# Heads' stage: head and value projections issued behind a pair of value products

## The chip, the core and the metric

The kernel runs on one core of a Trainium2 chip as one program. The core's engines that matter here are TensorE (PE in the rows, its weight loads PEld), ScalarE (ACT), VectorE (DVE) and GpSimd (POOL). Each works through its own list of instructions in order and waits for the others by semaphores. The metric is the device time of one execution in microseconds (us). Before the change it is 4941.12 us, the median of 3 runs (4938.6 to 4942.31).

## The reference

The program is four pairs of a graph layer and an expert layer over 4096 nodes of 128 features, each with a layer norm ahead and a residual behind. The change lies in the second expert layer, a causal attention over heads:

```
sx  = x @ hl_w + hl_b                       # per head, 32 wide  (head projection)
q, k, v = sx @ wq[e], sx @ wk, sx @ wv      # 4 heads, 4 query sets e per head
att = softmax(q @ k.T * sqrt(32) + causal)  # 4096 x 4096 per head and query set
out = att @ v                               # then a gated mix over e, a norm, a small MLP
```

Attention therefore takes 16 causal softmaxes over 4096 positions, in 32-bit accuracy: the 16-bit operands are split in a high and a low part, and stacked to 96 rows.

## The kernel before

All layers run one after the other. In the heads' stage the 4096 positions are 8 groups of 512 per head; a unit is one head, one group of queries and one query set, 128 units in all, and two units are done together (a window). A function, `Schedule` (L1668), writes out by hand one list of events, and every engine walks through this list in its own order-preserving loop in `heads_stage` (L1797). The events, with the lines at which TensorE issues them:

- X (L1835): head projection of a group, one 32-bit product, 128 rows by 96 columns, 512 wide. ScalarE copies it out twice (L1976, L1977), GpSimd makes the low part (L2057).
- Q (L1842): a query or key product, 16-bit, 96 by 96, 512 wide. ScalarE copies it out twice (L1984, L1987), GpSimd makes the low part (L2064).
- V (L1848): value projection, four 32-bit products from 32 rows. VectorE copies it out three times (L2193 to L2195).
- M (L1860, on the diagonal also L1863): scores of 128 queries by 512 keys for the row maximum, which VectorE takes (L2202). T (L1871) turns the maxima round; ScalarE copies them (L1992).
- E (L1886, on the diagonal also L1889): a step's two score products, keys by queries, 16-bit; ScalarE takes the exponential of each (L2002).
- A (L1902): value products of a step, 32-bit, 64 columns wide, two units side by side. They use the exponentials of a step some steps back, and are issued for two steps at once: a pair of value products.
- O (L1911), G (L1919), H (L1928): what comes out of a window is turned back, normed and gated. Ahead of O, ScalarE copies the sums out (L2009), behind it VectorE works on them (L2215, L2218, L2221).

The PSUM banks are shared out so: three for E in turn, so that a score product waits for the exponential of the third one before it (`exped`, L1884); four in a ring for X, Q, V, M, T, O, G, H and the later ones, so that each of these waits until the one four places ahead of it has been read (`ring_wait`); one for A.

A step of the list is: E, maxima up to one short of a goal, one piece (an X, Q or V out of the list `coming`, or nothing), then in every second step the pair A A with what hangs on it (`_close`), then one more maximum. The goal runs ahead of E, by 22 blocks at the start and up to 84 later. Blocks of a group may be issued only when its four query products stand in the list (`projected`). The pieces of a coming group are put in with gaps; X, three empty steps, then Q (keys) and V.

Of the kernel before, what the change touches and what calls it, by code (L numbers as in the profile page):

```python
# [34 lines left out]
class Core:  # L35


    def __init__(self, nc, ctx):
        self.nc, self.ctx, self.n, self.sems = nc, ctx, 0, []
        self.x = self.keep("x_nat", [P, T, D])  # L40
        self.xn = self.keep("x_normed", [P, T, D])
        self.xT = self.keep("x_normedT", [P, N])
        self.ident = self.keep("ident", [P, P])
        self.ident16 = self.keep("ident16", [P, P], FP16)
        self.deg = self.keep("deg", [P, T])
        self.banks = ctx.enter_context(nc.psum_tensor("banks", [P, 8, GW], FP32))
        self.psum = [self.banks[:, i, :] for i in range(8)]
# [1530 lines left out]
DELAY = 4  # L1578
# [89 lines left out]
class Schedule:  # L1668


    def __init__(self):
        turns = [g for i in range(G // 2) for g in (G - 1 - i, i)]
        self.order = [n * G + (turns[i] if n else i) for n in range(HEADS) for i in range(G)]
        self.place = {st: p for p, st in enumerate(self.order)}
        self.units = [(st // G, st % G, e) for st in self.order for e in range(QS)]
        blocks = [("M", u, r, c) for u, (n, sg, e) in enumerate(self.units) for r in range(GT) for c in range(sg + 1)]
        ends = {}
        for i, x in enumerate(blocks):
            ends[x[1]] = i + 1
        ev, waiting, k, m, turned, projected = [], [], 0, 0, 0, 0  # L1680
        self.late, self.mixing, self.owed = [], [], None

        def keys(st, gap):
            return [("X", st)] + [None] * gap + [("Q", st, QS), ("V", st)]

        def queries(p):
            return [("Q", self.order[p], e) for e in range(QS)] if p < STEPS else []

        keys_in = {0: [2, 3], 1: [4, 5], 2: [6, 7]}
        for n in range(1, HEADS):  # L1690
            for i in range(G):
                p = 3 + i // 3 if n == 1 else (n - 1) * G + 2 + i // 4 * 2
                keys_in.setdefault(p, []).append(n * G + i)

        def maxima(upto):

            nonlocal m, turned
            while m < min(upto, len(blocks)) and blocks[m][1] // QS < projected:
                ev.append(blocks[m])
                m += 1  # L1700
                if turned < len(self.units) and m >= min(ends[turned] + TURN_LAG, len(blocks)):
                    ev.append(("T", turned))
                    turned += 1

        for p in range(2):
            ev.extend(keys(p, 0) + queries(p))
        projected = 2
        coming = []
        maxima(FIRST_LEAD)
        for w in range(len(self.units) // 2):  # L1710
            n, sg, e = self.units[2 * w]
            if e == 0:
                p = w // 2
                wanted = [keys(st, 3) for st in keys_in.get(p, [])]
                if p < 2:
                    coming += wanted[0] + queries(p + 2) + wanted[1]
                else:
                    steps = 2 * GT * (sg + 1)
                    pieces = queries(p + 2) + [x for piece in wanted for x in piece]
                    for i, piece in enumerate(pieces):  # L1720
                        coming += [piece] + [None] * (min(steps // len(pieces), 3) - 1 if pieces else 0)
            for j in range(GT * (sg + 1)):
                if j == 0:
                    maxima(ends[2 * w + 1])
                    while turned <= 2 * w + 1:
                        ev.append(("T", turned))
                        turned += 1
                ev.append(("E", w, j, k))
                waiting.append(("A", w, j, k))
                k += 1  # L1730
                goal = 2 * k + min(FULL_LEAD, FIRST_LEAD + k)
                maxima(goal - 1)
                if coming:
                    piece = coming.pop(0)
                    if piece is not None:
                        ev.append(piece)
                        projected += piece[0] == "Q" and piece[2] == QS - 1
                if len(waiting) > DELAY + 1:
                    self._close(ev, waiting.pop(0), waiting.pop(0))
                maxima(goal)  # L1740
        while waiting:
            self._close(ev, waiting.pop(0), waiting.pop(0))
        if self.owed is not None:
            self._turn_back(ev)
        while self.late or self.mixing:
            self._pop(ev, self.late or self.mixing)
        self.events = ev

        self.users = [x for x in ev if x[0] in "MTOGHXQVPRSUW"]
        self.turn = {x: i for i, x in enumerate(self.users)}  # L1750
        self.rank = {}
        seen = dict.fromkeys("MTOGHXQVPRSUW", 0)
        for x in self.users:
            seen[x[0]] += 1
            self.rank[x] = seen[x[0]]

        self.needed = [max([self.rank["Q", st, e] for e in range(QS)] +
                           [self.rank["Q", k, QS] for k in range(st // G * G, st + 1)]) for st in self.order]

        self.dve_events = list(ev)  # L1760
        for i in range(len(ev) - 1):
            if ev[i][0] in "OVSW" and ev[i + 1][0] == "M":
                self.dve_events[i:i + 2] = [ev[i + 1], ev[i]]
# [663 lines left out]
```

## Time and profile before

| | us |
|---|---|
| median of 3 runs | 4941.12 |
| profiled execution, its own time | 4940.99 |
| its span | 4939.2 |
| heads' stage within it | about 1120 to 3580 |
| TensorE busy, whole span | 4381.8 (89%) |
| VectorE busy | 3384.9 (69%) |
| ScalarE busy | 2893.2 (59%) |
| GpSimd busy | 1143.9 (23%) |

The page sums up one profiled execution. Busy shares are means over stages with different limits; in the heads' stage, half of the whole time, TensorE is busy in nearly every slice. A timeline row gives the start, the length, the engine, the line, the names of what is written and read, and in brackets how long the engine sat idle ahead of it and who ended that. Rows of equal instructions are merged (x8). A 32-bit product shows as two instructions. The length of a TensorE instruction holds its way through the array too, so a stream is read from start to start.

### The profile page before, as it was taken

What the parts mean: (1) busy time and instruction counts of PE and PEld (TensorE: products, weight loads), DVE (VectorE), ACT (ScalarE), POOL (GpSimd) and SP (SyncE); (2) the same over time, 40 slices, a digit from 0 to 9 for tenths busy, and PEclk for the clock granted to TensorE, in tenths of its full rate; (3) what the DMA queues carried; (4) which work ended last, traced back from release to release, by engine and by line L of the source; (5) the groups of instructions that cost most, each with busy time, mean ns of one, the idle gap of its engine ahead of it and who ended that gap; (6) DMA issues with size and microseconds to landing.
All of it is one profiled execution on the core that took longest, in us unless ns stands there. A gap on an engine that the chain in (4) does not pass through costs nothing. (4 is left out here: it accounts for less than half of the span.)

```text
span 4939.2 us, 81875 instructions
## 1 busy us (share of the span) xinstructions
PE 4381.8 (89%) x29008; PEld 2565.3 (52%) x29008; DVE 3384.9 (69%) x5380; ACT 2893.2 (59%) x4648; POOL 1143.9 (23%) x1999
## 2 busy tenths in 40 slices
PE   7778879967999999999999999999768879686998
PEld 3677668863433333333334333333368866574665
DVE  8885669975766666666666666666289977885454
ACT  6654457755665656666666666655355655555554
POOL 6201000013422113232133211444300000004555
PEclk9998989988999999999999999999889999898999
DMA  2670124420000000000000000000044410680000
GB/s 94 231 262 5 41 96 170 170 72 1 1 1 1 1 1 1 1 1 1 1 1 1 1 1 1 1 1 1 1 173 167 161 56 0 230 315 35 1 0 17
DMA packets 33695, 285.88 MB, mean 58 GB/s; under 512 B 5989, under 2 KB 14069, under 8 KB 16810
## 3 DMA queue, kind: packets, MB, share of 16 engines
q1 hardware_dynamic: 33450, 282.82, 15.5%
q8 instruction: 129, 2.11, 0.2%
q14 instruction: 116, 0.95, 0.1%
HBM read 280.71 MB, written 2.10 MB: 57 GB/s over the span
## 5 line engine op out<-in xcount | busy, mean ns | idle before, releaser
L2202 DVE TENSOR_REDUCE l1f_pm<-banks 128x1 f32<-128x512 f32 (+3 forms) x2304 | 1376.5, 642 | 695.7 <-PE banks L1860 404.6
L2002 ACT ACTIVATE l1f_PT<-banks 128x512 f32<-128x512 f32 (+3 forms) x2304 | 1135.8, 564 | 776.6 <-PE banks L1886 583.1
L1902 PE MATMUL banks<-l1f_PT,l1f_V 128*64 128x512 f32 (+3 forms) x4608 | 1036.4, 571 | 0.0
L1860 PE MATMUL banks<-l1f_kT,l1f_qT 96*128 96x512 f16 (+3 forms) x2304 | 771.5, 366 | 41.6 <-DVE l1f_at L2218 27.0
L1886 PE MATMUL banks<-l1f_qT,l1f_kT 99*128 99x512 f16 (+3 forms) x2304 | 687.6, 364 | 22.5 <-ACT l1f_PT L2002 20.2
L1902 PEld LDWEIGHTS banks<-l1f_PT,l1f_V 128*64 128x64 f32 x4608 | 280.0, 136 | 496.5 <-issue 247.6
L1860 PEld LDWEIGHTS banks<-l1f_kT,l1f_qT 96*128 96x128 f16 x2304 | 222.3, 98 | 510.7 <-DVE l1f_pm L2202 192.2
L1886 PEld LDWEIGHTS banks<-l1f_qT,l1f_kT 99*128 99x128 f16 x2304 | 215.2, 98 | 259.2 <-ACT l1f_PT L2002 144.6
L1449 PE MATMUL banks<-l2g_R,l2a_PT 128*128 128x129 f32 x2048 | 257.6, 279 | 31.3 <-ACT l2a_PT L1380 27.8
L1449 PEld LDWEIGHTS banks<-l2g_R,l2a_PT 128*128 128x128 f32 x2048 | 240.8, 192 | 44.7 <-ACT l2a_PT L1380 38.4
L1449 PE MATMUL banks<-l1g_R,l1a_PT 128*128 128x129 f32 x2048 | 253.3, 277 | 11.6 <-PE banks L1434 9.1
L693 POOL TENSOR_TENSOR l3e_halves<-l3e_hid,l3e_halves 128x512 f16<-128x512 f32 (+1 forms) x192 | 220.9, 1155 | 176.5 <-ACT l3e_halves L605 162.3
L2064 POOL TENSOR_TENSOR l1f_qT<-l1f_rest,l1f_qT 32x512 f16<-32x512 f32 x128 | 147.2, 1150 | 449.4 <-ACT l1f_rest L1987 445.1
L1449 PEld LDWEIGHTS banks<-l1g_R,l1a_PT 128*128 128x128 f32 x2048 | 239.0, 191 | 21.1 <-issue 16.3
L713 DVE SCALAR_TENSOR_TENSOR l3e_hid<-banks,l3e_sil 128x512 f32<-128x512 f32 (+1 forms) x192 | 132.4, 690 | 131.9 <-ACT l3e_sil L663 131.8
L663 ACT ACTIVATE l3e_sil<-banks 128x512 f32<-128x512 f32 (+1 forms) x192 | 114.1, 594 | 171.4 <-PE banks L285 171.4
L971 PE MATMUL banks<-l0a_Rs,l0a_high 128*128 128x258 f16 x1024 | 178.3, 276 | 38.9 <-DVE l0a_low L995 38.9
L971 PE MATMUL banks<-l3a_Rs,l3a_high 128*128 128x256 f16 x1024 | 175.4, 274 | 38.1 <-DVE l3a_low L995 38.1
L224 PE MATMUL banks<-ident,x_normed 128*128 128x128 f32 x256 | 44.9, 358 | 167.9 <-DVE x_normed L193 167.9
L1380 ACT ACTIVATE l2a_PT<-banks 128x1024 f32<-128x1024 f32 x128 | 128.5, 1019 | 108.1 <-PE banks L1434 100.9
L2070 POOL TENSOR_TENSOR l1f_m<-l1f_nm,l1f_zero 128x4 f16<-128x4 f32 x128 | 27.6, 215 | 695.2 <-DVEq L2207 690.2
L1380 ACT ACTIVATE l1a_PT<-banks 128x1024 f32<-128x1024 f32 x128 | 129.5, 1018 | 91.3 <-PE banks L1434 91.2
(449 smaller groups left out, 7919.1 us busy)
## 6 DMA issues: line engine op xcount, KB each, us to landing
l0a_tiles<-adjT_dram SPq DMA_DIRECT2D x32, 2048.0 KB, 7.8
l1a_tiles<-adj_dram SPq DMA_DIRECT2D x32, 2048.0 KB, 7.7
l2a_tiles<-adj_dram SPq DMA_DIRECT2D x32, 2048.0 KB, 7.7
l3a_tiles<-adjT_dram SPq DMA_DIRECT2D x32, 2048.0 KB, 7.8
l3f_w<-L_ffn_w_dram SPq DMA_DIRECT2D x2, 1364.0 KB
out_dram<-x_nat SPq DMA_DIRECT2D x1, 2048.0 KB, 8.7
l2f_w<-L_ffn_expert_w_dram SPq DMA_DIRECT2D x3, 384.0 KB, 5.1
l0f_w<-L_ffn_W_dram SPq DMA_DIRECT2D x1, 1024.0 KB, 5.6
```

Of the source, the lines that this page charges most:

```text
L663: nc.scalar.activation(sil[0:m, c, :], core.psum[c][0:m, :], ACT.Silu, scale=1.0 / WEIGHT_UNIT).then_inc(silued, 1)
L693: nc.gpsimd.tensor_tensor(halves[0:m, b, c, 1, :], hid[0:m, b, c, :], halves[0:m, b, c, 0, :], ALU.subtract).then_inc(split, 1)
L713: nc.vector.scalar_tensor_tensor(hid[0:m, s % 2, c, :], core.psum[C + c][0:m, :], 1.0 / WEIGHT_UNIT, sil[0:m, c, :], ALU.mult, ALU.mult).t ...
L971: last = nc.tensor.matmul(core.psum[q % 2][:, 0:2 * width], high[:, q % S, block_j], Rs[:, j, :, :].rearrange("p k w -> p (k w)"), start=( ...
L1380: nc.scalar.activation(PT[:, 2 * b:2 * b + 2, :], core.banks[:, 2 * (b % 2):2 * (b % 2) + 2, :], ACT.Exp if leaky else ACT.Copy).then_inc( ...
L1449: last = nc.tensor.matmul(core.psum[4 + q % OB][:, 0:D + 1], PT[:, j // GT, j % GT * P:(j % GT + 1) * P], R[:, j, :], start=(j == 0), stop ...
L1860: last = nc.tensor.matmul(bank[:, 0:width], h.qT[0:STACK, u // QS % QBUFS, e, r * P:(r + 1) * P], h.kT[0:STACK, n % 2, c * GW:c * GW + wid ...
L1886: last = nc.tensor.matmul(bank[:, lo:GW], h.kT[:, n % 2, j * P:(j + 1) * P], h.qT[:, w // 2 % QBUFS, e + ee, lo:GW], start=True, stop=not ...
L1902: last = nc.tensor.matmul(core.psum[OUT][ee * VW:(ee + 1) * VW, lo:GW], h.V[:, n % 2, j, :], h.PT[:, k % SLOTS, ee, lo:GW], start=(j == 0) ...
L2002: nc.scalar.activation(h.PT[:, k % SLOTS, ee, lo:GW], core.psum[b % SCORE_BANKS][:, lo:GW], ACT.Exp, scale=ROOT).then_inc(s["exped"], 1)
L2064: nc.gpsimd.tensor_tensor(dst, h.rest[lo:lo + HD, sch.rank[x] % 2, :], dst, ALU.subtract)
L2202: nc.vector.tensor_reduce(h.pm[:, r, c:c + 1], ring_bank(x)[:, 0:width], AX.X, ALU.max).then_inc(s["m_read"], 1)
```

## The change

In a step, the closing (A A and what hangs on it) now comes ahead of the piece and not behind it. A piece that is an X or a V is issued only in a step that closes, so that it stands behind the pair; in other steps it waits, and the pieces behind it too. A Q is issued in any step, but where the step closes it, too, now stands behind the pair.

```diff
                 maxima(goal - 1)
-                if coming:
+                closing = len(waiting) > DELAY + 1
+                if closing:
+                    self._close(ev, waiting.pop(0), waiting.pop(0))
+                wide = coming and coming[0] is not None and coming[0][0] in "XV"
+                if coming and (closing or not wide):
                     piece = coming.pop(0)
                     if piece is not None:
                         ev.append(piece)
                         projected += piece[0] == "Q" and piece[2] == QS - 1
-                if len(waiting) > DELAY + 1:
-                    self._close(ev, waiting.pop(0), waiting.pop(0))
                 maxima(goal)
```

No instruction is added or taken away, and no operand changes. The lines of `heads_stage` move down by two (L1860 is L1862 in the new kernel).

TensorE around a head projection (l1f_hlw) in mid-stage, before: it stands in a step without value products, and the pair (l1f_PT, l1f_V) follows one step later.

```order
L1886 MATMUL banks<-l1f_qT,l1f_kT 128x512 x2
L1860 MATMUL banks<-l1f_kT,l1f_qT 128x512
L1835 MATMUL banks<-x_normedT,l1f_hlw 96x512
L1860 MATMUL banks<-l1f_kT,l1f_qT 128x128
L1863 MATMUL banks<-l1f_tri,l1f_unit 128x128
L1886 MATMUL banks<-l1f_qT,l1f_kT 128x512 x2
L1860 MATMUL banks<-l1f_kT,l1f_qT 128x512
L1902 MATMUL banks<-l1f_PT,l1f_V 64x512 x4
```

The same projection on TensorE in the new order:

```order
L1904 MATMUL banks<-l1f_PT,l1f_V 64x512 x4
L1837 MATMUL banks<-x_normedT,l1f_hlw 96x512
L1862 MATMUL banks<-l1f_kT,l1f_qT 128x512
L1888 MATMUL banks<-l1f_qT,l1f_kT 128x512 x2
L1862 MATMUL banks<-l1f_kT,l1f_qT 128x512 x2
L1888 MATMUL banks<-l1f_qT,l1f_kT 128x512 x2
L1862 MATMUL banks<-l1f_kT,l1f_qT 128x512
L1904 MATMUL banks<-l1f_PT,l1f_V 64x512 x4
```

The pair stood between the projection and the second score step behind it; now it stands ahead of the projection, and two score steps (l1f_qT,l1f_kT) follow without one.

TensorE around a key product (l1f_wks), before, with a value projection (l1f_wvi) one step later:

```order
L1886 MATMUL banks<-l1f_qT,l1f_kT 128x512 x2
L1860 MATMUL banks<-l1f_kT,l1f_qT 128x512
L1842 MATMUL banks<-l1f_sxs,l1f_wks 96x512
L1860 MATMUL banks<-l1f_kT,l1f_qT 128x256
L1863 MATMUL banks<-l1f_tri,l1f_unit 128x128
L1886 MATMUL banks<-l1f_qT,l1f_kT 128x512 x2
L1860 MATMUL banks<-l1f_kT,l1f_qT 128x512
L1848 MATMUL banks<-l1f_wvi,l1f_sx 128x64 x4
L1902 MATMUL banks<-l1f_PT,l1f_V 64x512 x4
```

The same key product in the new order:

```order
L1904 MATMUL banks<-l1f_PT,l1f_V 64x512 x4
L1930 MATMUL banks<-l1f_gw,l1f_atT 128x4 x4
L1844 MATMUL banks<-l1f_sxs,l1f_wks 96x512
L1862 MATMUL banks<-l1f_kT,l1f_qT 128x512
L1888 MATMUL banks<-l1f_qT,l1f_kT 128x512 x2
L1862 MATMUL banks<-l1f_kT,l1f_qT 128x384
L1865 MATMUL banks<-l1f_tri,l1f_unit 128x128
L1862 MATMUL banks<-l1f_kT,l1f_qT 128x512
L1888 MATMUL banks<-l1f_qT,l1f_kT 128x512 x2
L1862 MATMUL banks<-l1f_kT,l1f_qT 128x512
L1904 MATMUL banks<-l1f_PT,l1f_V 64x512 x4
L1850 MATMUL banks<-l1f_wvi,l1f_sx 128x64 x4
```

The 16-bit key product moved behind a pair, too, and the value projection from ahead of its pair to behind it.

TensorE near the start of the stage (group 2 of the first head), before: maxima blocks (l1f_kT,l1f_qT) stand in every step.

```order
L1842 MATMUL banks<-l1f_sxs,l1f_wks 96x512
L1860 MATMUL banks<-l1f_kT,l1f_qT 128x512
L1886 MATMUL banks<-l1f_qT,l1f_kT 128x384
L1889 MATMUL banks<-l1f_triT,l1f_unit 128x128
L1886 MATMUL banks<-l1f_qT,l1f_kT 128x384
L1889 MATMUL banks<-l1f_triT,l1f_unit 128x128
L1860 MATMUL banks<-l1f_kT,l1f_qT 128x384
L1863 MATMUL banks<-l1f_tri,l1f_unit 128x128
L1871 MATMUL banks<-ident,l1f_m 128x128 x4
L1860 MATMUL banks<-l1f_kT,l1f_qT 128x512
L1848 MATMUL banks<-l1f_wvi,l1f_sx 128x64 x4
L1902 MATMUL banks<-l1f_PT,l1f_V 64x512 x2
```

TensorE behind the same key product in the new order:

```order
L1844 MATMUL banks<-l1f_sxs,l1f_wks 96x512
L1888 MATMUL banks<-l1f_qT,l1f_kT 128x512 x4
L1904 MATMUL banks<-l1f_PT,l1f_V 64x256 x2
L1904 MATMUL banks<-l1f_PT,l1f_V 64x128 x2
L1850 MATMUL banks<-l1f_wvi,l1f_sx 128x64 x4
L1888 MATMUL banks<-l1f_qT,l1f_kT 128x512
L1891 MATMUL banks<-l1f_triT,l1f_unit 128x128
L1888 MATMUL banks<-l1f_qT,l1f_kT 128x512
L1891 MATMUL banks<-l1f_triT,l1f_unit 128x128
L1844 MATMUL banks<-l1f_sxs,l1f_wqs 96x512
L1888 MATMUL banks<-l1f_qT,l1f_kT 128x384
```

The blocks of the maxima are gone from these steps: they may stand only behind the group's fourth query product, which the held pieces have pushed back, and follow there in one run.

## Rows read from the trace of the kernel before

**Rows 1.** Stretches of the span: length, busy us of each engine (instructions), clock.

```profile
1120.00:3580.00 2460.00, 2342.47 (x12080) 914.55 (x12080) 1547.42 (x2936) 1489.27 (x2977) 751.22 (x1638) 0.98 0.00 1
1155.00:1294.00 139.00, 123.31 (x685) 56.80 (x686) 92.38 (x194) 84.42 (x168) 58.79 (x124) 0.95 0.00 1
```

**Rows 2.** Waits in the stage: who, for whom, us in total, times, longest.

```profile
PEld banks L1860 <- DVE l1f_pm L2202: 192.2, 287, 1.0
...
PEld banks L1886 <- ACT l1f_PT L2002: 144.6, 345, 1.2
```

**Rows 3.** Timeline of TensorE, a pair of value products and a value projection.

```profile
2005.17 0.38 PE L1860 MATMUL banks<-l1f_kT,l1f_qT 96*128 96x512 f16 x1
2005.48 1.94 PE L1902 MATMUL banks<-l1f_PT,l1f_V 128*64 128x512 f32 x8
2007.35 0.39 PE L1860 MATMUL banks<-l1f_kT,l1f_qT 96*128 96x512 f16 x1
...
2008.07 0.38 PE L1860 MATMUL banks<-l1f_kT,l1f_qT 96*128 96x512 f16 x1
2008.38 1.10 PE L1848 MATMUL banks<-l1f_wvi,l1f_sx 32*128 32x64 f32 x8
```

**Rows 4.** Timeline of all engines around a head projection.

```profile
2012.91 0.38 PE L1860 MATMUL banks<-l1f_kT,l1f_qT 96*128 96x512 f16 x1
...
2013.13 1.02 PE L1835 MATMUL banks<-x_normedT,l1f_hlw 128*96 128x512 f32 x2
...
2013.99 0.22 PE L1860 MATMUL banks<-l1f_kT,l1f_qT 96*128 96x128 f16 x1
...
2014.19 0.68 ACT L1976 ACTIVATE l1f_sx<-banks,l1f_hlb 96x512 f32<-96x512 f32 x1
...
2015.35 1.07 ACT L2002 ACTIVATE l1f_PT<-banks 128x512 f32<-128x512 f32 x2
```

**Rows 5.** Timeline of ScalarE behind the key product issued at 2004.31.

```profile
2005.10 0.59 ACT L1984 ACTIVATE l1f_kT<-banks 96x512 f16<-96x512 f32 x1
...
2006.32 1.08 ACT L2002 ACTIVATE l1f_PT<-banks 128x512 f32<-128x512 f32 x2
2008.11 1.09 ACT L2002 ACTIVATE l1f_PT<-banks 128x512 f32<-128x512 f32 x2 [0.71 <-PE banks L1886]
```

**Rows 6.** Timeline, a query product ahead of a window's last value products.

```profile
2366.60 0.38 PE L1842 MATMUL banks<-l1f_sxs,l1f_wqs 96*96 96x512 f16 x1
...
2367.43 0.61 ACT L1984 ACTIVATE l1f_qT<-banks 96x512 f16<-96x512 f32 x1
...
2368.66 0.60 ACT L2009 ACTIVATE l1f_oT<-banks 128x512 f32<-128x512 f32 x1
...
2368.81 0.38 PE L1886 MATMUL banks<-l1f_qT,l1f_kT 99*128 99x512 f16 x1
2369.16 2.06 ACT L2002 ACTIVATE l1f_PT<-banks 128x512 f32<-128x512 f32 x4
...
2369.81 0.39 PE L1886 MATMUL banks<-l1f_qT,l1f_kT 99*128 99x512 f16 x1 [0.62 <-ACT l1f_PT L2002]
```

**Rows 7.** Timeline of TensorE at a window's turning back (L1911).

```profile
2229.17 1.94 PE L1902 MATMUL banks<-l1f_PT,l1f_V 128*64 128x512 f32 x8
2231.04 0.66 PE L1911 MATMUL banks<-ident,l1f_oT 128*128 128x128 f32 x4
...
2232.46 0.38 PE L1842 MATMUL banks<-l1f_sxs,l1f_wqs 96*96 96x512 f16 x1
2233.85 0.39 PE L1860 MATMUL banks<-l1f_kT,l1f_qT 96*128 96x512 f16 x1 [1.01 <-DVE l1f_at L2218]
```

**Rows 8.** Timeline of VectorE at the same turning back.

```profile
2232.01 0.69 DVE L2202 TENSOR_REDUCE l1f_pm<-banks 128x1 f32<-128x512 f32 x1 [2.04 <-PE banks L1863]
...
2233.37 0.42 DVE L2218 TENSOR_TENSOR l1f_at<-banks,l1f_rec 128x256 f32<-128x256 f32 x1
```

**Rows 9.** Timeline of VectorE, four maxima in a row.

```profile
2003.85 2.54 DVE L2202 TENSOR_REDUCE l1f_pm<-banks 128x1 f32<-128x512 f32 x4 [1.36 <-PE banks L1860]
```

## The prediction

> **What bounds the kernel now.** I read first the busy time of the engines by stretch, to see which engine fills the heads' stage [rows 1]: of its 2460 us TensorE is busy 2342, VectorE 1547, ScalarE 1489. What TensorE loses there reaches the end, since every layer follows the one before. Next the list of waits [rows 2]: TensorE's weight loads wait 345 times on the exponentials (144.6 us, for E) and 287 times on the maxima (192.2 us, for M). So E has no slack towards ScalarE: whatever comes late there is late on TensorE. Last the timeline, start to start, for what an instruction costs in its place.
>
> **What the change is for: the switches.** A 16-bit product of 512 columns takes 0.22 us from start to start. Ahead of a pair of value products it takes 0.31 (2005.17 to 2005.48), and the pair takes 1.87, where its eight streams at 0.215 make 1.72 [rows 3]. Going in and out costs so 0.09 + 0.15 = 0.24 us. Counted in the whole order, 38 pieces that stood between 16-bit products (30 X, 8 V) come behind a pair; at 0.24 each that is 9 us.
>
> But the rows do not charge a head projection for it: the product ahead of it takes 0.22 (2012.91 to 2013.13), it takes 0.86 itself, four streams of 0.215 [rows 4]. In 32 bits or not, an X of 128 by 96 goes in and out for nothing. The V does pay to go in, 0.31 (2008.07 to 2008.38) [rows 3]. And a pair followed by 32-bit transposes takes 1.87 as well [rows 7], so leaving a pair costs the same whatever follows. So X gains nothing; 22 of the V's stood directly ahead of a pair already and swap sides; the 8 others gain 0.09 each, 0.7 us. Bounds for the part: 9 us gained, and a few tenths lost where a V now follows O or G; I take 0.7 gained, since the X rows are the very instruction that moves.
>
> The Trainium skill, TensorEngine Tiling (Array Packing), Key Properties, says that a change of tiling mode drains TensorE, and a change of tile alone does not. By that rule, too, the price hangs on the shape (64 columns for A, 32 rows for V, the whole array for X and Q) and not on 32 bits. The rows of X agree.
>
> **What the change moves on ScalarE's account.** The order on ScalarE hardly changes: two copies for X or Q, between the exponentials of one step and the next. What changes is when TensorE delivers. (No transfer is moved: the stage's DMA share is 0.00 [rows 1].) Before, behind every X and every Q past the first groups there stood a pair, 1.87 us, ahead of the second next E; ScalarE used that time: after the key product of 2004.31 it copies at 2005.10, is at exponentials again at 2006.32, and has 0.71 us to spare before the next [rows 5]. In the new order 70 of the Q's and 24 of the X's stand behind the pair, with two E's following before the next pair. (Q are moved by this too, though they are 16-bit: the closing comes ahead of every piece.) The two copies now stand directly ahead of the exponentials that the second product of the second E waits for.
>
> - For Q, from its start: product 0.38 [rows 6], hand-over 0.04 (2013.13 + 1.02 to 2014.19 [rows 4]), two copies and the way to the exponential 1.22 (2005.10 to 2006.32 [rows 5]), exponential 0.59 and hand-over 0.06 (2369.16 to 2369.81 [rows 6]): 2.29 us. TensorE is there after Q, M, E, M, M and one half of E: seven products of 0.216, 1.51 us. Wait: 0.78 us.
> - For X: 1.06 to its first copy, 1.16 to the exponential [rows 4], 0.65 on: 2.87. TensorE: 0.86 + 6 x 0.216 = 2.16. Wait: 0.71 us.
>
> The trace of before holds such a case. Where a Q stands ahead of the last pair of a window, that pair is short and the copy of the sums (L2009) follows Q's two; exponentials start at 2369.16, and E's second product comes 1.00 us behind its first instead of 0.22: 0.78 us lost [rows 6]. Bounds per piece: 0, as with the key product [rows 5], and 0.78 + 0.60 where L2009 falls in with it. I take the worked-out waits, since the one row with a late exponential shows that size.
>
> The sum over the new order: 43 Q at 0.78 = 33.5; 9 Q with one further product of 0.22 ahead of the second E, at 0.56 = 5.0; 18 Q behind a window's last pair, where ScalarE's copy of the sums (0.60) begins as the pair ends, some 0.17 behind Q's start, and Q's two so 0.35 later, at 1.13 = 20.3; 24 X at 0.71 = 17.0. Together 75.8 us. The 19 places of the old kind [rows 6] go: 19 x 0.78 = 14.8 us back. Net +61.
>
> The Trainium skill, TensorE: Matmul & The Clock Gate, opening table, has ScalarE's queue as strictly first in, first out, so an exponential that is ready does not pass a copy that still waits for Q. The order of the copies and exponentials in rows 6 agrees.
>
> **The turning back.** At O, VectorE takes a maximum first (2232.01) and O's product only at 2233.37, and the fourth ring user behind O, mostly an M, waits for it: 1.39 us from Q to M instead of 0.22, 1.17 lost [rows 7, 8]. For 13 of 64 O's an X, Q or V now stands directly behind, which gives VectorE the O ahead of the maximum. Bounds: 0 and 13 x 1.17 = 15 us; I take half of that, 7 us gained.
>
> **The start of the stage.** Held pieces push back the query products of groups 2 and 3 of the first head. For 6 and then 10 steps no M may be issued, and 22 and 34 of them follow in a run. VectorE needs 0.62 us for one (three starts in 2.54 - 0.69 [rows 9]), TensorE 0.22: 56 x 0.40 = 22 us. The stretch already holds 139 - 123.3 = 15.7 us of idle TensorE [rows 1], much of it for VectorE. Bounds: 0 and 22; I take the difference, 6 us lost.
>
> **Sum.** -0.7 + 61 - 7 + 6 = +59 us. On the profiled execution, 4940.99 us and within 0.2 us of the median: 5000 us.
>
> **Rivals.**
> - *Faster: the switch is by data type after all.* X gains 0.24 behind a pair, though not between 16-bit products, and ScalarE keeps up because the E's wait anyway. For it: the weight loads of A do start late. Against it: X's 0.22 and 0.86, and the 0.78 of rows 6. It gives 4941 - 9 - 7 = 4925 us. It decides if the waits at E stay under 0.15 us per piece (94 x 0.15 = 14). Chance 0.06.
> - *No change: the wait at E takes the place of waits on VectorE.* While E waits, VectorE catches up, and some of the 192 us on the maxima [rows 2] go. Against it: the waits of M sit behind O and Q in other steps, and a gap in weight loads is mostly hidden. If nearly all of the 61 were repaid: 4945 us. Chance 0.06.
> - *Much slower: the start and GpSimd.* The runs of M cost their 22 us in full, O's gain is none, and GpSimd, which now finds X and Q behind the pieces of the norm that the closing issues, delays the splits: 4941 + 61 + 22 + 5 = 5029 us or over. For it: VectorE is the slower side in a run by 0.62 to 0.22. Against: it was idle before the run. Chance 0.10.
> - *The forecast*, 4965 to 5025 us: 0.78.
>
> A difference under 0.2%, 10 us, is not told from none here. Faster 0.06, same 0.06, slower 0.88. Range: 4960 to 5028 us; it leaves out the first two rivals and half of the third.
>
> **What would show it.** In the changed kernel's trace the wait of L1888 for L2004 should rise by some 60 us; at an X or Q behind a pair, with two E's following, the second product of the second E should start 0.7 to 0.8 us late. ScalarE's and TensorE's busy times hardly change. X should take 0.86 and the pair 1.87 as before. Around 1180 to 1260 us there should be stretches of TensorE at VectorE's pace. I am wrong if L1888 waits no longer than before, or if a pair before an X takes well under 1.87.

## The result and the profile after

The changed kernel takes 5033.65 us, the median of 4 runs (5032.83 to 5035.61), against 4940.79 for the kernel before: 1.019 times as long, with a 95% interval of 1.0177 to 1.0203. That is 93 us slower, where 59 were forecast; the time lies 6 us above the range. The profiled execution after took 5032.83 us.

The head of the page after, busy time of each engine over the span:

```profile
span 5031.0 us, 81875 instructions
PE 4421.1 (88%) x29008; PEld 2569.5 (51%) x29008; DVE 3383.1 (67%) x5380; ACT 2894.6 (58%) x4648; POOL 1143.3 (23%) x1999
```

The instructions are as many as before, and VectorE, ScalarE and GpSimd are busy as long as before. The heads' stage alone became longer, from 2458.2 to 2551.1 us (first to last of its events in the two traces). TensorE's busy time rose by 39 us without any work added. Two things in the rows can raise it, and their shares are not told apart: a product that has waited shows its whole length (0.38 us), while one in a row is overlapped by its neighbours (0.22 from start to start), and in a stretch below it ran at the lower clock.

Two stretches of the kernel after: length, busy us (instructions) of PE, PEld, DVE, ACT, POOL, then the clock. They answer to [rows 1]; the first is the stage, the second the same 139 us near its start:

```profile
1120.00:3670.00 2550.00, 2379.02 (x12076) 914.45 (x12077) 1544.98 (x2928) 1490.06 (x2976) 750.64 (x1638) 0.97 0.00 1
1155.00:1294.00 139.00, 118.47 (x584) 50.16 (x582) 79.37 (x167) 68.41 (x138) 45.12 (x107) 0.84 0.00 1
```

In the second row TensorE issued 584 instructions where it issued 685 before, at a mean clock of 0.84 and not 0.95. So part of the loss lies at the start. Waits of the kernel after in the stage (who, for whom, us in total, times, longest):

```profile
PEld banks L1888 <- ACT l1f_PT L2004: 219.3, 408, 2.1
PEld banks L1862 <- DVE l1f_pm L2204: 158.8, 244, 1.0
PE banks L1888 <- ACT l1f_PT L2004: 69.7, 112, 1.6
PEld banks L1862 <- DVE l1f_at L2220: 38.0, 38, 2.2
...
PE banks L1862 <- POOLq L2067: 11.4, 3, 5.9
...
PEld banks L1873 <- DVE l1f_V L2197: 8.4, 9, 1.5
```

The weight loads of E wait 219.3 us on the exponentials, where they waited 144.6 [rows 2]: +75. On the products themselves it is 69.7 us at 112 places, against 20.2 at 45 before:

```profile
PE banks L1886 <- ACT l1f_PT L2002: 20.2, 45, 0.7
```

The bracket of a row leaves out some of a wait, since the product ahead shows longer when nothing follows it at once: at the two pieces below a lateness of 0.70 and 0.68 us shows as 0.55 and 0.52 of idle time. With 0.15 for each of the 67 further places the growth of 49.5 becomes 60 us. Taken directly, as the start of a step's second score product behind its first less 0.22, summed over all steps, it is +64 us (45 before, 109 after). The waits of M on the maxima fell by 33 us in weight loads, and those on O (L2220) by 8. New are waits on V's last copy (L2197) and a longer one on GpSimd (L2067).

A query product (here of the keys, l1f_wks) behind a pair, TensorE's timeline after:

```profile
2032.46 0.42 PE L1844 MATMUL banks<-l1f_sxs,l1f_wks 96*96 96x512 f16 x1
...
2032.99 0.59 PE L1888 MATMUL banks<-l1f_qT,l1f_kT 99*128 99x512 f16 x2
...
2033.86 0.38 PE L1888 MATMUL banks<-l1f_qT,l1f_kT 99*128 99x512 f16 x1
...
2034.78 0.39 PE L1888 MATMUL banks<-l1f_qT,l1f_kT 99*128 99x512 f16 x1 [0.55 <-ACT l1f_PT L2004]
```

ScalarE in the same stretch:

```profile
2032.91 0.59 ACT L1986 ACTIVATE l1f_kT<-banks 96x512 f16<-96x512 f32 x1 [0.66 <-PE banks L1844]
2033.52 0.59 ACT L1989 ACTIVATE l1f_rest<-banks 32x512 f32<-32x512 f32 x1
2034.13 2.06 ACT L2004 ACTIVATE l1f_PT<-banks 128x512 f32<-128x512 f32 x4
```

The second product of the second E starts 0.92 us behind the first (2033.86 to 2034.78) and not 0.22: 0.70 late. ScalarE sits idle for 0.66 us and then works without a gap: two copies from 2032.91, the exponentials only from 2034.13. A head projection behind a pair, TensorE after:

```profile
2588.72 1.94 PE L1904 MATMUL banks<-l1f_PT,l1f_V 128*64 128x512 f32 x8
2590.59 1.10 PE L1837 MATMUL banks<-x_normedT,l1f_hlw 128*96 128x512 f32 x2
2591.53 0.38 PE L1862 MATMUL banks<-l1f_kT,l1f_qT 96*128 96x512 f16 x1
...
2592.62 0.38 PE L1888 MATMUL banks<-l1f_qT,l1f_kT 99*128 99x512 f16 x1
...
2593.52 0.39 PE L1888 MATMUL banks<-l1f_qT,l1f_kT 99*128 99x512 f16 x1 [0.52 <-ACT l1f_PT L2004]
```

The pair ahead of X takes 1.87 (2588.72 to 2590.59), as long as ahead of an M [rows 3]. X takes 0.94, and not 0.86 [rows 4]. The E behind is 0.68 late. So the mechanism of the forecast is there in its size at these two places. What is missing from the sum must be elsewhere, and the experiments look for it.

### The profile page after: what moved, and what is told of

It is laid out like the page before. It is cut to its first block and busy times, and to the rows that moved or that the text cites. A ratio compares the mean times of both kernels' runs of the same rounds, so it can differ in the third digit from the quotient of the medians.

```text
span 5031.0 us, 81875 instructions
## 1 busy us (share of the span) xinstructions
PE 4421.1 (88%) x29008; PEld 2569.5 (51%) x29008; DVE 3383.1 (67%) x5380; ACT 2894.6 (58%) x4648; POOL 1143.3 (23%) x1999
## 5 line engine op out<-in xcount | busy, mean ns | idle before, releaser
L1862 PE MATMUL banks<-l1f_kT,l1f_qT 96*128 96x512 f16 (+3 forms) x2304 | 772.7, 372 | 47.5 <-DVE l1f_at L2220 23.1
L1888 PE MATMUL banks<-l1f_qT,l1f_kT 99*128 99x512 f16 (+3 forms) x2304 | 703.2, 366 | 71.8 <-ACT l1f_PT L2004 69.7
L1862 PEld LDWEIGHTS banks<-l1f_kT,l1f_qT 96*128 96x128 f16 x2304 | 224.1, 99 | 468.0 <-DVE l1f_pm L2204 158.8
L1888 PEld LDWEIGHTS banks<-l1f_qT,l1f_kT 99*128 99x128 f16 x2304 | 216.1, 98 | 337.5 <-ACT l1f_PT L2004 219.3
L693 POOL TENSOR_TENSOR l3e_halves<-l3e_hid,l3e_halves 128x512 f16<-128x512 f32 (+1 forms) x192 | 220.9, 1155 | 176.3 <-ACT l3e_halves L605 162.3
L1434 PE MATMUL banks<-ident,l1a_tiles 128*128 128x128 f32 x1024 | 135.7, 277 | 41.9 <-DVE l1a_tiles L1313 30.3
```

Source lines behind the costliest of these rows:

```text
L693: nc.gpsimd.tensor_tensor(halves[0:m, b, c, 1, :], hid[0:m, b, c, :], halves[0:m, b, c, 0, :], ALU.subtract).then_inc(split, 1)
L1434: last = nc.tensor.transpose(bank[:, r % GT * P:(r % GT + 1) * P], turned_from[:, q if leaky else q % LB, j * P:(j + 1) * P], core.ident[: ...
L1862: last = nc.tensor.matmul(bank[:, 0:width], h.qT[0:STACK, u // QS % QBUFS, e, r * P:(r + 1) * P], h.kT[0:STACK, n % 2, c * GW:c * GW + wid ...
L1888: last = nc.tensor.matmul(bank[:, lo:GW], h.kT[:, n % 2, j * P:(j + 1) * P], h.qT[:, w // 2 % QBUFS, e + ee, lo:GW], start=True, stop=not ...
```

## The experiments

Each time is a median beside the kernel before on the same chip, which took 4939.7 to 4941.5 us.

In four of the profiled executions (Q alone, X alone, the early rule, the copies later) the part behind the heads' stage, which no edit touches, took 1366 us and not 1360. The same 65 us of the last layer, kernel before and then X alone, with the granted clock as the third number from the end:

```profile
4480.00:4545.00 65.00, 47.24 (x324) 31.89 (x322) 27.90 (x64) 41.52 (x92) 30.12 (x36) 0.80 0.00 1
4510.00:4575.00 65.00, 47.68 (x284) 32.86 (x283) 26.17 (x62) 38.49 (x85) 26.87 (x32) 0.74 0.00 1
```

So 6 us of these executions' times (the medians lie within 2 us of them, only Q's is 5 lower) is no cost inside the heads' stage, and what set the clock there is not known. The profiles give the stage alone, first to last of its events: Q alone +26 us, X alone +30, V alone +14, the early rule +29, the late rule +59, the change +93.

### One kind of piece at a time

In each of three kernels only one kind of piece goes behind the pair; the others keep their place ahead of it. The edit, with the one letter changed between them ("Q", "X", "V"):

```diff
-                if coming:
...
+                closing, ahead = len(waiting) > DELAY + 1, coming and (coming[0] is None or coming[0][0] not in "Q")
+                if ahead:
+                    put()
-                if len(waiting) > DELAY + 1:
+                if closing:
                     self._close(ev, waiting.pop(0), waiting.pop(0))
+                if not ahead and coming and (closing or coming[0][0] == "Q"):
+                    put()
```

Q alone:

> Only the 16-bit query and key products go behind the pair; X and V stay where they were. Theory (late exponentials behind Q's copies): 50 Q at 0.8 us each, less the 19 waits at a window's last pair at 0.78 that go, 40 - 15 = 25 us: 4966 us. Rival (the price or gain is in moving 32-bit products): 4941 us, no change.

Measured: 4967.79 us, 1.0055 (1.0039 to 1.0072).

X alone, held for the closing step:

> Only the head projections go behind the pair and wait for a step that closes; Q and V keep their place in a step. Theory: 30 X at 0.71 us = 21, and 5 to 10 us at the start, where up to 17 maxima are held back: 4967 to 4972 us. Rival (a switch between 16-bit and 32-bit is saved at each): 30 x 0.24 = 7 us gained, 4934 us.

Measured: 4976.15 us, 1.0074 (1.0057 to 1.0091).

V alone:

> Only the value projections go behind the pair; X and Q keep their place. Theory (behind a pair, VectorE takes the maximum that follows before V's three copies, so V's ring bank comes free late and the fourth user behind it waits: 10 us in the trace of the change): 4947 to 4953 us. Rival (V only saves the way into another shape, 8 x 0.09 us, as the prediction had it): 4940 us.

Measured: 4954.3 us, 1.0029 (1.0018 to 1.0041).

None of the three gains, the 32-bit X and V as little as the 16-bit Q. The times alone could still hide a small gain under the waits; the rows decide against the rival by which the switch goes by data type, since the pair takes 1.87 ahead of an X as ahead of an M.

X's 30 us in the stage are within its theory, and V's 14 a little above it. Q's 28 us (26 in the stage) are near the 25 of its theory, but only half of them come the way that it said. The waits of E in the kernel with Q alone grow from 20.2 to 30.4 us:

```profile
PE banks L1893 <- ACT l1f_PT L2009: 30.4, 54, 1.0
```

From start to start that is +14 us. The 42 Q's past the first groups cost 0.68 on average and the 8 in the first groups next to nothing, 28 us in all, and the 21 old places of [rows 6] give 16 back. Some 8 us more lie in the first 75 score steps, mostly behind query products.

In the stage the three together make 70 us and not 93. The lists of the kernels show most of the reason. A held X or V also shifts the pieces behind it, so that in the change 80 Q's stand behind a pair with two E's following; with Q alone it is 50, with X or V alone none. The second products of the second E behind those 80 are late by 58 us in all, behind the 50 by 28. These 30 us are more than the 23 that are missing; what the single kernels lose elsewhere, and the change does not, is not told apart.

V's excess has a name in the trace. The wait, in the stage of the kernel with V alone:

```profile
PEld banks L1867 <- DVE l1f_V L2202: 10.4, 19, 1.2
```

Before, V's bank was waited for in 0.4 us in all. The same place in the changed kernel, TensorE:

```profile
2813.68 1.10 PE L1850 MATMUL banks<-l1f_wvi,l1f_sx 32*128 32x64 f32 x8
...
2816.48 0.40 PE L1873 MATMUL banks<-ident,l1f_m 128*128 128x128 f16 x4 [0.51 <-DVE l1f_V L2197]
```

and VectorE:

```profile
2815.14 0.69 DVE L2204 TENSOR_REDUCE l1f_pm<-banks 128x1 f32<-128x512 f32 x1 [2.53 <-PE banks L1862]
2815.75 0.28 DVE L2195 COPY l1f_sx<-banks 128x128 f32<-128x128 f32 x1
...
2816.14 0.28 DVE L2197 COPY l1f_V<-banks 128x128 f32<-128x128 f32 x1
```

V's products start at 2813.68; VectorE, though idle, takes the maximum behind V first, since its list puts an M that directly follows a V ahead of it. That M is issued behind V, so V's copies start only at 2815.75, and the fourth ring user behind V finds its bank still full. Before, a pair stood directly behind 22 of the V's, and the list took only 8 M's ahead of a V; in the changed kernel it takes 28.

### V alone, with VectorE taking V before the maximum

```diff
-            if ev[i][0] in "OVSW" and ev[i + 1][0] == "M":
+            if ev[i][0] in "OSW" and ev[i + 1][0] == "M":
```

> Value projections behind the pair, as in the run with V alone (4954 us), but VectorE makes V's three copies before the maximum that follows instead of after it. Theory (V's ring bank comes free late because the maximum of 0.69 us stands first): the waits for V's bank, 10 us over all, shrink to a few, 4944 to 4948 us. Rival (the loss lies in V's place on TensorE or in other waits): 4952 to 4956 us.

Measured: 4943.87 us, 1.0006 (0.9997 to 1.0016); the waits on l1f_V are gone. So 10 of V's 14 us are this ring bank. And with it gone V behind the pair still gains nothing; its +2 us cannot be told from zero.

### The rule late, and the rule early

The new rule for X, Q and V from the 60th score step on, the old order up to there; and the reverse.

The edit is that of the three kernels above, with one other line; here that of the late rule (the early one has `k >= 60`):

```diff
...
+                closing, ahead = len(waiting) > DELAY + 1, coming and (k < 60 or coming[0] is None or coming[0][0] not in "XQV")
```

> The new rule for X, Q and V from the 60th score step on; up to there the order of before. Theory (the held pieces starve the maxima at the start, which then come in runs at VectorE's pace, and this costs all of the 23 us that the trace loses up to that step): about 5011 us. Rival (the start costs only the 6 us of the prediction and the rest is elsewhere): 5025 us or over.

Measured, late: 4997.8 us, 1.0117 (1.01 to 1.0134).

> The new rule only up to the 60th score step, the order of before behind it. Theory (the start alone costs what the new rule from step 60 on lacks, 5034 - 4998 = 36 us, by maxima that come in runs): 4965 to 4980 us, with the idle time of TensorE between 1155 and 1300 us up by some 23 us. Rival (the start costs its predicted 6 us, the rest is an interplay with the later steps): 4947 us.

Measured, early: 4975.29 us, 1.0071 (1.0054 to 1.0088).

The late rule undercuts both of its expectations; they had left too much to the steps behind the 60th. In the stage the rest costs 59 us and the start 29, together 88 of the 93; taken as the change less the late rule the start is 34, so some 5 us come only where both stand together. The start was put at 6. The early rule's time is where its theory had it, but 6 us of it lie behind the stage, and TensorE's idle time from 1155 to 1300 us rose by 5 us and not by the 23 expected. The waits on the exponentials, first of the late kernel, on TensorE's products:

```profile
PE banks L1893 <- ACT l1f_PT L2009: 58.8, 100, 1.6
```

then of the early one:

```profile
PE banks L1893 <- ACT l1f_PT L2009: 27.3, 51, 1.3
```

Most of the growth at E (20.2 before) belongs to the late part, +39 of +50, but the start has some of it, too. Of the start's loss three parts can be read in the changed kernel's timeline. First the runs of maxima, with VectorE as the slower side (VectorE, after):

```profile
1260.27 8.94 DVE L2204 TENSOR_REDUCE l1f_pm<-banks 128x1 f32<-128x512 f32 x16 [10.23 <-PE banks L1862]
...
1269.59 8.86 DVE L2204 TENSOR_REDUCE l1f_pm<-banks 128x1 f32<-128x512 f32 x16
```

and TensorE, after, from the fourth query product of a group over the first of the run to the E behind it:

```profile
1253.35 0.42 PE L1844 MATMUL banks<-l1f_sxs,l1f_wqs 96*96 96x512 f16 x1
1259.65 1.01 PE L1862 MATMUL banks<-l1f_kT,l1f_qT 96*128 96x512 f16 x2 [5.88 <-POOLq L2067]
...
1278.13 1.06 PE L1888 MATMUL banks<-l1f_qT,l1f_kT 99*128 99x512 f16 x2
```

A maximum takes 0.55 us here ((8.94 - 0.69) / 15), and the 34 blocks of this run last from 1259.65 to 1278.13, 18.5 us, where 34 products at 0.216 take 7.3. The run before it (22 blocks, 1194.42 to 1205.44) takes 11.0 and not 4.8. The two lose 17.4 us against TensorE's own pace, 2.4 of them in five turnings (L1873) that stand among the blocks: 15 for the maxima. But the same 56 blocks had not been free before: from start to start they take 27.1 us here and 18.2 in the kernel before. The runs cost 9 us net.

Second, the wait ahead of the run: TensorE stands still for 5.88 us, since no M may come before the query product of 1253.35 has been copied and split. GpSimd, after, in that stretch:

```profile
1253.97 1.05 POOL L2087 TENSOR_TENSOR l1f_mixed<-l1f_at,l1f_gs 128x512 f32<-128x512 f32 x1 [0.18 <-issue]
...
1256.84 1.32 POOL L2095 TENSOR_TENSOR l1f_mixed<-l1f_mixed 128x256 f32<-128x256 f32 x2
1258.31 1.15 POOL L2066 TENSOR_TENSOR l1f_qT<-l1f_rest,l1f_qT 32x512 f16<-32x512 f32 x1
```

The closing now stands ahead of the piece, so GpSimd does the norm's pieces (1253.97 to 1258.2) before Q's split at 1258.31, while ScalarE had Q's last copy begun at 1254.41. These waits for GpSimd sum to 11.4 us; they were 5.4 before: +6.0. Third, score steps with nothing between (TensorE, after):

```profile
1239.00 0.81 PE L1888 MATMUL banks<-l1f_qT,l1f_kT 99*128 99x512 f16 x3
1241.07 0.39 PE L1888 MATMUL banks<-l1f_qT,l1f_kT 99*128 99x512 f16 x1 [1.26 <-ACT l1f_PT L2004]
```

Where an E stands directly behind an E, the fourth product waits 1.26 us. Over the first 60 steps such lateness grew by 10.4 us (the start-to-start sum of above, cut at step 60). Together 9 + 6 + 10 = 25 of the 29 us; the rest is not told apart. The three parts are read from the timeline, and none was taken away by itself.

The clock is part of it. The 15 us from 1195, after, and TensorE at the end of the run:

```profile
1195.00:1210.00 15.00, 14.10 (x55) 5.51 (x54) 14.55 (x29) 3.83 (x7) 1.61 (x8) 0.54 0.00 1
```

```profile
1205.44 1.06 PE L1888 MATMUL banks<-l1f_qT,l1f_kT 99*128 99x512 f16 x2
1206.30 1.06 PE L1862 MATMUL banks<-l1f_kT,l1f_qT 96*128 96x512 f16 x2
```

TensorE had stood still for 2.91 us ahead of 1194.42 and then followed VectorE's pace; the clock granted there is 0.54 (before, in the same 15 us, 1.00), and a product of 512 columns takes 0.43 (1206.30 for two from 1205.44), the lower of the two levels (1.2 GHz and not 2.4). Within the run VectorE, the slower side, hides much of that. Behind it two E's and four M's take 3.5 us from start to start, where the same ones took 1.8 before.

### The copies later on ScalarE alone

The changed kernel, with TensorE's list kept. On ScalarE, the copies of an X or Q that has no pair ahead of the second next E are put behind the next E's exponentials.

```diff
...
+                kinds = "".join(y[0] for y in row[i + 1:i + 13])
+                first = kinds.find("E")
+                if 0 <= first < 3 and "A" not in kinds[:kinds.find("E", first + 1)]:
+                    near.add(x)
+        for x in ev:
+            if x in near:
+                held.append(x)
+                continue
+            self.act_events.append(x)
+            if x[0] == "E":
+                self.act_events += held
+                held = []
...
-            for x in sch.events:
+            for x in sch.act_events:
```

> The new order on TensorE as it is; on ScalarE alone the two copies of an X or Q that has no pair of value products ahead of the second next score step go behind the next step's exponentials instead of ahead of them. Theory (the second score step waits for exponentials that stand behind those copies): the mid-stage waits of the score products fall from 101 us back to 45 to 50 us, and the time from 5034 to about 4980 us. Rival (it is the place on TensorE itself, a switch or the ring banks, and not the copies): 5025 to 5040 us, as before the edit.

Measured: 5125.49 us, 1.0376 (1.0359 to 1.0393): 92 us slower than the changed kernel (87 in the stage), against an expected gain. TensorE in this kernel, behind a key product:

```profile
2071.97 0.42 PE L1861 MATMUL banks<-l1f_sxs,l1f_wks 96*96 96x512 f16 x1
...
2073.37 0.65 PE L1905 MATMUL banks<-l1f_qT,l1f_kT 99*128 99x512 f16 x2
2075.20 0.39 PE L1879 MATMUL banks<-l1f_kT,l1f_qT 96*128 96x512 f16 x1 [1.18 <-ACT l1f_rest L2006]
```

and its waits in the stage:

```profile
PE banks L1879 <- ACT l1f_rest L2006: 79.9, 68, 1.8
PE banks L1879 <- ACT l1f_sxs L1996: 33.3, 26, 1.8
...
PE banks L1905 <- ACT l1f_PT L2021: 12.1, 32, 0.6
```

E's waits are gone as meant, from 69.7 to 12.1 us: the copies were what the exponentials waited for. But the banks of Q and X are now read late, and the fourth ring user behind them, an M, waits for them: 79.9 + 33.3 us that were not there. Between two E's without a pair ScalarE has no place for two more copies in either order; whoever is put last is the one that TensorE waits for. The expectation missed because it counted only one of the two buffers, the three banks of E, and not the ring of four.

The Trainium skill, TensorE: Matmul & The Clock Gate, opening table, calls ScalarE's queue a strict first in, first out. The two kernels agree: with the same work on TensorE and ScalarE, the order of ScalarE's list alone took 58 us of waiting from E and put 113 us on M.

### Pieces held back where the old order is late

If a copy near the exponentials is what costs, the kernel before should gain where it had such places: a piece ahead of a window's last pair [rows 6], or in the step behind an O. In the kernel before, from step 60 on, an X or Q waits where the closing ends a window (`ends_pair`) or an O has come since the last A (`turned_back`).

```diff
-                if coming:
+                closing = len(waiting) > DELAY + 1
+                ends_pair = closing and waiting[1][2] == GT * (self.units[2 * waiting[1][1]][1] + 1) - 1
+                turned_back = any(x[0] == "O" for x in ev[-14:][::-1][:next((i for i, x in enumerate(ev[-14:][::-1]) if x[0] == "A"), 0)])
+                if coming and (k < 60 or coming[0] is None or coming[0][0] == "V" or not (ends_pair or turned_back)):
```

> From the order of before, the other way round: from the 60th score step on, an X or Q is held for a step where a window's last pair or the step behind O would follow it. Theory: the 21 waits of 0.78 us at a window's last pair go (16 us), and at 22 turnings back the wait falls from 0.9 to 0.55 us (8 us): 4917 us. Rival (TensorE finds other waits in their place): 4935 to 4941 us.

Measured: 4927.23 us, 0.9973 (0.9963 to 0.9982): faster by 13 us, between the two expectations. The waits in the stage:

```profile
PE banks L1863 <- DVE l1f_at L2221: 14.4, 24, 2.0
...
PE banks L1889 <- ACT l1f_PT L2005: 9.6, 26, 0.6
```

Those of E halve (20.2 to 9.6) and those of M on O fall (27.0 before). From start to start E's second products gain 13 us; M's gain on O is partly taken back by later waits elsewhere (the turnings L1874 wait 17.4 us on O and GpSimd, 11.3 before), so that 13 us are left in all.

### O's reading of its bank ahead of the maximum

The wait behind O [rows 7, 8] stands by itself, so it was taken away by itself, in the kernel before: VectorE does O's reciprocal and product, which free the bank, ahead of the maximum that follows, and O's second product ("o") behind it.

```diff
-            if ev[i][0] in "OVSW" and ev[i + 1][0] == "M":
+            if ev[i][0] in "VSW" and ev[i + 1][0] == "M":
                 self.dve_events[i:i + 2] = [ev[i + 1], ev[i]]
...
+            elif x[0] == "M" and i and self.dve_events[i - 1][0] == "O":
+                split += [x, ("o", self.dve_events[i - 1][1])]
...
+                elif x[0] == "o":
```

> Order of before on TensorE; on VectorE the reciprocal and product of O, which free its ring bank, go ahead of the maximum that follows, and the product with the mask behind it. Theory (the fourth ring user behind O waits for VectorE, 45 us in all, because a maximum of 0.69 us stands first): 4910 to 4918 us. Rival (the maximum read later makes its own bank late, and the wait only moves by one): 4935 to 4945 us.

Measured: 4905.58 us, 0.993 (0.9913 to 0.9947): 35 us faster, more than the theory's 22 to 30. TensorE behind an O in this kernel:

```profile
2298.08 0.38 PE L1852 MATMUL banks<-l1f_sxs,l1f_wqs 96*96 96x512 f16 x1
2298.29 0.38 PE L1870 MATMUL banks<-l1f_kT,l1f_qT 96*128 96x512 f16 x1
```

and VectorE:

```profile
2297.35 0.21 DVE L2225 RECIPROCAL l1f_rec<-banks 128x8 f32<-128x8 f32 x1 [1.77 <-PE banks L1921]
2297.63 0.42 DVE L2228 TENSOR_TENSOR l1f_at<-banks,l1f_rec 128x256 f32<-128x256 f32 x1
2297.97 0.68 DVE L2212 TENSOR_REDUCE l1f_pm<-banks 128x1 f32<-128x512 f32 x1
```

From Q to M are 0.21 us, where [rows 7] had 1.39. So the list of VectorE that puts the maximum ahead was the cause of that wait, as it is of V's above.

### Both

> Both of these edits of before together. If the two waits are separate, the gains add up, less the 8 us that both claim at the turnings back: about 4895 us; if they are one and the same slack, no better than the better of the two.

Measured: 4895.78 us, 0.9911 (0.9894 to 0.9927). This version beats both kernels, the one before by 44 us. The two gains (13 and 35) nearly add up to it. In it the pieces stay ahead of the pair, the opposite order to the change.

## Why the prediction was wrong

The direction was right, and so were its main mechanism and the larger terms; the time was outside the range, because one term was far too small and one was missing.

- **The switches**, -0.7: nothing speaks against it. The pair takes 1.87 ahead of X as ahead of M, and V alone, with its bank read early, is within 0.2% of the kernel before; a gain of 0.7 us is too small to be told. A small miss: in the 18 places directly between a pair and an M, X takes 0.94 and not 0.86, some 1.5 us. The Trainium skill, TensorEngine Tiling (Array Packing), Key Properties, names a change of tiling mode as what drains TensorE; the pair's 1.87 ahead of pieces of either data type agrees.
- **E's waits behind late exponentials**, +61: right in its mechanism and near in size. Past step 60 they grew by 54 us, over the whole stage by 64; that the whole lies so near 61 is in part luck, since 10 of it are starved steps of the start. Read place by place past the first groups, the plain Q's lose 0.79 each (0.78 forecast), those behind a window's last pair 1.07 (1.13), the X's 0.66 (0.71). One class was wrong: with one further product ahead of the second E a Q loses 0.17 and not 0.56. The 21 old places of [rows 6] are gone, with their 16 us.
- **The turning back**, -7: near; the waits of M on O fell by 8 us in weight loads and by 4 on the products.
- **The start**, +6: this step failed. It measured 29 us in the stage by the early rule alone, and 34 as the change less the late rule. The step priced only the runs of maxima. These lose 15 us to VectorE's pace (22 forecast, at 0.62 a maximum where it was 0.55) and cost 9 net, so they were not far off. What the step put at nothing came on top: score steps left with nothing between them wait for exponentials (+10), and the run waits for GpSimd's split of the fourth query product (+6). Nor was the 15.7 us of idle time VectorE's alone: VectorE ended 7.2 of it, GpSimd 5.4. In the same 139 us after, VectorE ended 3.0, GpSimd 8.8 and ScalarE's exponentials 6.2: the old waits on VectorE shrank as the step had hoped, and others took their place. The rival of a much slower kernel had named GpSimd, and the runs in full, and its 5029 is near the time; but it also took O's gain for none, which was wrong, and named neither the starved score steps nor V.
- **V's ring bank**: not in the sum at all, about +10. The prediction had seen at O that VectorE's list takes the following maximum first; it did not ask what the same list does to a V that loses the pair behind it.

With the measured terms: -0.7 + 1.5 + 54 - 8 + 10 = 57 past the start, where the late rule measured 59; with 29 to 34 for the start 86 to 91, against 93. The waits at E in the start (10) are in the 29 to 34.

Of what was to be seen, the wait of L1888 rose by 50 to 75, the second products are late by 0.7, the pair takes 1.87, and TensorE goes at VectorE's pace at 1194 to 1205 and 1260 to 1278. Not seen: X at 0.86, and an unchanged busy time of TensorE.

Left open: some 5 us that the start costs only together with the rest, and what is left of the start's 29 us beside the 25 that were read.

## What to carry to other kernels

Here a product whose reader also served the main loop belonged just ahead of the long step, where that reader had slack, and not behind it; moving the reader's work later only moved the wait to the other buffer. When a change delays pieces that others depend on, count each engine in the chain from the delayed piece to its first user, and what the gap itself leaves bare; before setting idle time off against a new cost, see which engine ends each of the waits in it. A rule that holds some pieces shifts those behind them, so count the places in the new list and not in the old one. A list that lets one reader pass another has to be weighed again at every place where the order around it changes.

## What the runs showed of the hardware that was not expected

- The 32-bit head projection of 128 by 96 takes 0.86 us between 16-bit products [rows 4] but 0.94 directly behind a pair of 64-column products (2590.59 to 2591.53).
- After standing still for 2.91 us and then following VectorE, TensorE was granted 0.54 of the clock in the 15 us from 1195, where the kernel before had 1.00, and 512 columns took 0.43 us instead of 0.216. In the last layer, which no edit touches, the profile of X alone has more time at the lower level, too (0.74 of the clock against 0.80 in 65 us).
- Sixteen maxima in a row take 0.55 us each, less than the 0.62 read from three [rows 9].
